# The scratch stores of a transposing two-layer graph kernel, issued by ScalarE instead of SyncE

### What does this kernel compute?

```python
def layer0(h):                       # W, diag, par of users and items
    e = concat([par_u[0]*par_u[1]*(diag_u[:,None]*h_u @ W_u) + h_u,
                par_i[0]*par_i[1]*(diag_i[:,None]*h_i @ W_i) + h_i])
    g = adj @ (adj.T @ e)
    return (g - mean(g)) * rsqrt(var(g) + 1e-5) * gamma + beta + h

def layer1(x):                       # K = 4
    t0, t1 = x, adj @ x
    out = t0 @ weight[0] + t1 @ weight[1]
    for k in (2, 3):
        t2 = 2.0 * (adj @ t1) - t0
        out = out + t2 @ weight[k]
        t0, t1 = t1, t2
    return out + bias

x = x + layer0(relu(layernorm(x)))
x = x + layer1(relu(layernorm(x)))
```

### Which lines change?

The wait for the turned block and the store that follows it leave SyncE's loop. ScalarE waits and issues them on its own DMA queue: the store of block s-1 right after the copy of the first half of block s, and that of the last block behind the loop of copies, once the next half is split. The same blocks go to the same places, and the same semaphores are raised when a store has landed. SyncE's loop keeps the loads and the one store of `pscr`.

```diff
@@ SyncE @@
             for s in range(NBLK):
-                J, i = divmod(s, NB)
                 if s + NAT < NBLK:
                     sp.wait_ge(nat_used, 2 * s + 2)
                     load_a(s + NAT)
-                sp.wait_ge(turned, 2 * s + 2)
-                sp.dma_start(scr[J, i], aT[:, s % SLOTS, :, :]).then_inc(stored[s % SLOTS], 16)
                 if s == 4:
                     sp.wait_ge(part_ready, NO)
                     sp.dma_start(pscr, xin[:, :, :]).then_inc(part_out, 16)
@@ ScalarE @@
+            def store(s):
+                J, i = divmod(s, NB)
+                act.wait_ge(turned, 2 * s + 2)
+                act.dma_start(scr[J, i], aT[:, s % SLOTS, :, :]).then_inc(stored[s % SLOTS], 16)
+
             def turn_copy(u):
                 s, h = divmod(u, 2)
...
                 a.activation(aT[:, s % SLOTS, 2 * h:2 * h + 2, :], psT[:, b:b + 2, :], ACT.Copy).then_inc(turned, 1)
+                if s and h == 0:
+                    store(s - 1)
@@ ScalarE, loop over half blocks @@
                 if 2 * LAG <= u < NU_A:
                     turn_copy(u)
+                if u == NU_A:
+                    store(NBLK - 1)
```

### What does the profiler show before the change?

How to read it: one execution, slowest core, us unless ns; L and a number is a source line. 1 busy time by engine, 2 the same in 40 slices (tenths; PEclk the granted TensorE clock), 3 DMA queues, 4 the chain that set the end, 5 groups by cost and what they waited for, 6 DMA issues and landing times.

```text
span 1387.3 us, 20999 instructions
## 1 busy us (share of the span) xinstructions
PE 1289.9 (93%) x8313; PEld 1093.8 (79%) x8313; DVE 885.0 (64%) x923; ACT 882.2 (64%) x976; POOL 106.3 (8%) x120
## 2 busy tenths in 40 slices
PE   4899999999999999999956799999999999999998
PEld 4789999999999999999944566677777877885666
DVE  3113444444444444444447998888887778889997
ACT  2336656566566565665645777777776667778886
POOL 1000000000000000000055311111111200000000
PEclk9779999999999999999987699999999999999999
DMA  5649999999999999999754599899888898999994
GB/s 169 242 165 416 318 318 323 322 322 323 325 316 325 321 325 320 328 322 320 278 217 152 217 397 373 337 354 348 347 338 324 302 335 331 365 367 377 422 420 175
DMA packets 106196, 436.84 MB, mean 315 GB/s; under 512 B 14669, under 2 KB 14709, under 8 KB 66165
## 3 DMA queue, kind: packets, MB, share of 16 engines
q1 hardware_dynamic: 103984, 434.14, 86.9%
q0 software_dynamic: 384, 1.05, 0.2%
q10 hardware_dynamic: 1732, 0.33, 0.1%
HBM read 328.01 MB, written 107.48 MB: 314 GB/s over the span
## 4 chain that ended last, share of the span: by engine, by line
PE 78%; DVE 9%; issue 6%; ACT 4%; POOL 1%; ACTq 1%; DVEq 0%; POOLq 0%
PE t_acc L787 20%; PE psT L785 14%; PE acc L802 7%; PE accs L881 7%; PE acc L803 6%; PE accs L884 6%; DVE loB L712 6%; PE accs L886 5%; PE accs L885 5%; PE accs L882 5%; ACT hiB L527 3%; PE t_acc L836 1%; PE fin L906 1%; POOL loA L370 1%; PE fin L913 1%
## 5 line engine op out<-in xcount | busy, mean ns | idle before, releaser
L712 DVE TENSOR_TENSOR loB<-blkT,hiB 128x1024 fp32r<-128x1024 f32 x420 | 503.5, 1254 | 66.0 <-ACT hiB L527 63.8
L787 PEld LDWEIGHTS t_acc<-evec,nat 128*128 128x128 f32 x3200 | 471.3, 198 | 16.1
L787 PE MATMUL t_acc<-evec,nat 128*128 128x64 f32 x3200 | 476.4, 251 | 0.0
L527 ACT ACTIVATE hiB<-blkT 128x1024 fp32r<-128x1024 f32 x420 | 424.9, 1055 | 47.3 <-PE accs L886 29.4
L785 PE MATMUL psT<-ident,nat 128*128 128x128 f32 x1600 | 452.1, 283 | 0.0
L639 DVE TENSOR_TENSOR loA<-aT,hiA 128x1024 fp32r<-128x1024 f32 x190 | 236.3, 1244 | 326.0 <-ACT hiA L463 326.0
L456 ACT ACTIVATE aT<-psT 128x1024 f32<-128x1024 f32 x200 | 205.2, 1026 | 285.5 <-PE psT L785 285.5
L785 PEld LDWEIGHTS psT<-ident,nat 128*128 128x128 f32 x1600 | 311.6, 195 | 8.9
L881 PE MATMUL accs<-hiB,vw 128*128 128x512 f32 x440 | 196.2, 446 | 25.0 <-DVE loB L712 24.0
L463 ACT ACTIVATE hiA<-aT 128x1024 fp32r<-128x1024 f32 x200 | 209.4, 1048 | 2.7 <-PE acc L803 2.7
L802 PE MATMUL acc<-hiA,tT 128*128 128x512 f32 x400 | 178.4, 446 | 28.0 <-POOL loA L370 22.8
(11 more groups left out here) (101 smaller groups left out, 643.5 us busy)
## 6 DMA issues: line engine op xcount, KB each, us to landing
blkT<-scr SPq DMA_DIRECT2D x210, 1024.0 KB, 6.6
nat<-in_adj SPq DMA_DIRECT2D x100, 1024.0 KB, 9.6
scr<-aT SPq DMA_DIRECT2D x100, 1024.0 KB, 11.3
xin<-in_x SPq DMA_DIRECT2D x5, 256.0 KB, 5.6
pscr<-xin SPq DMA_DIRECT2D x1, 1280.0 KB, 5.7
part<-pscr SPq DMA_DIRECT2D x1, 1280.0 KB, 9.4
result<-outacc POOLq DMA_DIRECT2D x8, 128.0 KB, 5.9
result<-outacc SPq DMA_DIRECT2D x2, 128.0 KB, 2.0
```

The source lines that it names most:

```text
L527: a.activation(hiB[:, (b + 1) % HR, :, :], blkT[:, slot, 2 * h:2 * h + 2, :], ACT.Copy).then_inc(b_hi, 1)
L712: v.tensor_tensor(loB[:, b % HR, :, :], blkT[:, slot, 2 * h:2 * h + 2, :], f32(hiB[:, (b + 1) % HR, :, :]), ALU.subtract).then_inc(b_lo, 1)
L787: last = mm(t_of[J % 2][:, k, :], nat[:, s % NAT, m, k * P:(k + 1) * P], evec[:, i * TB + m, :], start=i == 0 and k == 0 and m == 0, stop= ...
```

### How long did it take before?

| | |
|---|---|
| time before, median of 3 | 1390.56 us (1389.92 to 1393.05) |
| the profiled execution's time | 1389.14 us |
| its span | 1387.3 us |
| TensorE busy (matmul) | 1289.9 us, 93% |
| VectorE, ScalarE, GpSimd busy | 885.0, 882.2, 106.3 us |
| 0 to 140 us: TensorE busy | 111.2 us |
| 140 to 690 us: TensorE busy | 550.0 of 550 us, 321 GB/s moved |
| 690 to 780 us: TensorE busy | 58.7 of 90 us |
| 780 to 1387 us: TensorE busy | 570.0 of 607 us |
| SyncE's queue | 434.14 of 436.84 MB |
| store of a turned block, issue to landing | 11.3 us (median of 100) |
| load of a block, issue to landing | 9.6 us (median of 100) |
| fetch of `part`, issue to landing | 9.4 us (one) |

### What was expected?

TensorE was taken to set the pace through most stores (0 us), with GpSimd's wait for part on the path at the turn into the second stage: 1390.56 - 3.5 = 1387.1 us, range 1384.5 to 1390.8 us.

### Faster or slower?

The edit hardly moved the run time (+0.28%).

The changed kernel takes 1394.40 us (median of 20 runs, 1391.64 to 1398.40), the one before 1390.17 us (20 runs, 1388.98 to 1393.05): a ratio of 1.0028, with a 95% interval of 1.0020 to 1.0036. It is slower by 4.2 us, 0.3%. The profiled execution of the changed kernel took 1393.93 us.

The account below looks back on a forecast made before the run.

Parts of the forecast that it names:

- 0 us either way between 140 and 690 us: First stage, where most stores lie: TensorE sets the pace and store issues fit ScalarE's idle time, so 0 us change.
- the turn into the second stage: Between first and second stage: SyncE's last store delays the fetch of part, so GpSimd's 3.5 us wait is on the path.
- The 3.5 us to be saved in the middle: Turn into the second stage: part lands by about 704.5 us, before GpSimd comes free at 706.2, so its 3.5 us wait goes.
- some 5.2: Turn into the second stage: the fetch of part is issued some 5.2 us earlier, after loA of half block 179.
- The sum: Whole kernel: 1390.56 - 3.5 = 1387.1 us, the shift handed on to the end.
- Blocked issues on ScalarE: Rival: full queue blocks ScalarE about 2 us in some stores, delaying hiA; ten 0.5 us delays give 1392 us; slower: 0.10.
- concurrent stores might slow another transfer: Rival, at the turn: concurrent stores slow part's transfer, leaving the time near 1390 us; chance of the same time 0.38.

### Why was the prediction wrong?

**The main cause.** The change makes one block load in the first 140 us, the head, late, and TensorE waits 3.6 us for it. SyncE cannot issue the load of block 9 before it has issued the store of `pscr` (the residual that is later fetched as `part`), for which it waits until about 91 us. When the load goes out, TensorE needs its data 11.9 us later, before the change (issued at 93.21; needed near 105.1, when the copy of the half block ahead began) as after it (91.17; needed at 103.1, where TensorE's wait began). Before, the stores from block 5 on stood behind that load on the same queue, and it landed in 9.5 us, 2.4 us in time. After, these stores went out on ScalarE's queue, the first of them at 90.48 us and so just ahead of `pscr` and the load: in the 15.5 us that the load took, 2.92 MB of theirs were moved and 2.77 MB of SyncE's, `pscr` and the load among it. 15.5 less 11.9 is the 3.6 us for which TensorE stood still. It then ran at half of its clock for 6.1 us (0.54 and 0.50 granted between 106 and 112 us; 1.2 GHz of 2.4). Stall and clock together moved the copies by 6.7 us. Over the whole stretch from the first to the last copy the changed kernel was 6.3 us longer (it had been 0.4 us ahead up to the stall), and none of it came later: the last 588.5 us of that stretch are as long as before.

The runs show that it lies there and is not spread out. With only the first ten stores on ScalarE's queue the kernel took 1396.39 us; with only those ten put back on SyncE's, 1388.65 us; and with all stores on ScalarE's queue but the load freed to go out at 80.93 us, 1388.51 us, against 1390.15 us before. It takes both: a load that goes out late, and early stores that no longer queue behind it.

The Trainium skill, page "DMA: Bandwidth & Descriptors", section "Queues, rings and completion order", says that each DMA engine takes turns between the queues that have work for it, packet by packet. The trace agrees that the two queues shared the engines: they moved 2.77 and 2.92 MB in the same 15.5 us. The turn by turn it does not show; it counts 874 packets of the one and 389 of the other.

**The step that failed: nothing was put down for the head.** The prediction expected 0 us either way between 140 and 690 us, where TensorE is busy for 550.0 of 550 us, and then took the turn into the second stage for all that remained. For 140 to 690 us it was right. The first 140 us it left out without a reason, and there the change cost the 6.7 us, 3.6 of stall and 3.1 of lower clock. The trace before had what was needed to see the danger: SyncE held up by its wait for `pscr`, the next load behind it with 2.4 us to spare, and 395 to 417 GB/s moved from 100 us on. A transfer with so little to spare, at a time when the DMA engines are full, had to be priced.

**The 3.5 us to be saved in the middle, as the fetch of `part` no longer waits behind the last store: right in kind, too large in size.** The fetch went out 3.2 us before the last copy of the stage began instead of 2.1 us after, 5.3 us earlier against that copy (forecast: some 5.2; the prediction's own figures, 700.25 less 694.9, give 5.35). GpSimd's 3.5 us of waiting vanished, and TensorE's longest wait for GpSimd fell from 9.8 to 5.8 us. The stretch from the last copy to the first `fin` matmul became 2.3 us shorter. About 1.1 us of the 3.5 was given back because GpSimd's ten adds took 8.89 us instead of 7.83. With the first ten stores back on SyncE's queue, holding the fetch back until the last block was turned brought back the 3.5 us wait and a stretch of 105.7 us, against 103.2 without. In the medians that was 1.3 us, with overlapping intervals, so the gain is plain in the traces and less so in the times.

**The sum.** 6.3 us lost in the first stage and 2.3 us won in the middle leave 4.0 us; the medians differ by 4.2 us. That they come so close is in part luck: the stretches are read from one execution of each kernel, whose spans differ by 4.8 us, since the last stage up to its second pass was 2.5 us longer in the changed kernel and its first copy came 1.7 us earlier.

**The rivals as put.** Blocked issues on ScalarE did not come: before, a few of SyncE's store issues in the head had taken 1.0 to 2.2 us, but on ScalarE the issues of all hundred stores took 0.32 to 0.35 us, and the copies kept their 3.26 us. That concurrent stores might slow another transfer was named, but of the wrong one: `part` landed sooner (7.7 us instead of 9.4), a block load in the head later.

**What stays open.** The change does two things to the early stores: it puts them on a second queue, and it issues each only after the next block's first copy. Block 5 was turned by 79.3 us, but its store went out at 90.48 us, next to `pscr` and the load of block 9; between 79 and 90.4 us the DMA engines had moved only 57 GB/s. That store is up to 1.05 MB of the 2.92. How much of the stall would be left had it gone out at once was not tried.

The changed kernel's runs spread over 6.8 us, those before over 4.1 us. In its profile the granted clock of the last stage fell to 0.96 and 0.98 in two stretches of 80 us (880 to 1040 us), where the kernel before had 1.00. The kernel with the store of `pscr` moved to ScalarE's queue too, which has no stall in the head, had 0.95 and 0.99. So such dips do not need the stall; what sets them off was not tried.

### What carries over to other kernels?

A single queue in order can act as a priority. Here, of the 3.07 MB that moved between the issue and the landing of the urgent load, 2.36 MB were that load and the transfer ahead of it; with the stores on a queue of their own, these took half of what moved. Before moving stores to a second queue, look for the load that is issued late and needed soon, and compare its time to landing with the time until it is needed, above all where the engines are full. Look at start and end of a stage by themselves, as a steady stretch without waits says nothing of them; and first free the late load from what it stands behind, which here turned a loss of 4.2 us into a gain of 1.6 us.

### What did the runs show of the hardware?

A stall of TensorE cost nearly as much again by the clock. After 3.6 us without data it ran at half of its clock for 6.1 us, and the copies behind it came 6.7 us late in all. After the stall of 2.4 us, in the kernel with only the first ten stores on ScalarE's queue, it ran at full clock for 0.9 us more and then at half for about 3.3 us; the copies came 4.2 us late.

GpSimd's ten adds took 7.83 us in the three kernels where it had waited for `part`, and 8.87 to 8.91 us in the three where it went on at once. What they shared then with VectorE or the transfers was not tried.
